# B and C rows in one transfer, dt of the first chunk alone, B of two units from TensorE, and the second half's activations inside the loop

**Profile.** The page is one execution under the profiler, slowest core; times in us unless marked ns, Lnnn a source line. Parts: engine busy times, 40 slices in busy tenths (PEclk is TensorE's granted clock), DMA queues, the critical chain, the costliest instruction groups (busy, mean ns, idle before and its releaser), DMA issues.

```text
span 243.5 us, 3865 instructions; the slowest of 8 cores (238.1 to 243.5 us)
## 1 busy us (share of the span) xinstructions
PE 182.9 (75%) x1130; PEld 163.5 (67%) x1130; DVE 194.4 (80%) x371; ACT 154.4 (63%) x437; POOL 139.6 (57%) x154
## 2 busy tenths in 40 slices
PE   0785042553361699788999999999788699999993
PEld 0544042553251697677988788888687599999993
DVE  2468599999999998777999999999968357566665
ACT  2377899988786868465779786787609722423340
POOL 4200776889996933631977597969862014545500
PEclk9999659555578555979999999999999859999999
DMA  6308997699999999704243802620000000000000
GB/s 157 88 11 171 209 265 230 73 252 311 278 286 239 284 308 289 242 0 90 73 122 24 280 26 34 161 46 22 0 3 1 0 0 24 0 0 3 3 3 22
DMA packets 11205, 28.18 MB, mean 116 GB/s; under 512 B 3344, under 2 KB 5808, under 8 KB 11184
## 3 DMA queue, kind: packets, MB, share of 16 engines
q1 hardware_dynamic: 10576, 26.92, 41.8%
q10 hardware_dynamic: 608, 1.01, 1.8%
HBM read 27.52 MB, written 0.41 MB: 115 GB/s over the span
## 4 chain that ended last, share of the span: by engine, by line
PE 29%; POOL 20%; DVE 16%; issue 16%; DMA 11%; ACT 5%; SPq 0%; POOLq 0%; DVEq 0%; ACTq 0%
DMA Ct<-bc_rows 7%; POOL Ct L462 6%; POOL Bt L451 6%; DVE e L991 6%; PE y_sum L585 5%; PE e L642 3%; PE f L609 3%; PE y_sum L642 3%; PE f L604 3%; ACT W1H L831 3%; PE f L605 3%; POOL S L530 3%; PE f L615 2%; DMA GR<-gate_rows 2%; DMA X<-in_x 2%
## 5 line engine op out<-in xcount | busy, mean ns | idle before, releaser
L585 PE MATMUL y_sum<-Ct,y_order 128*128 128x128 f32 (+1 forms) x280 | 50.3, 343 | 39.4 <-DVE Ct L1001 39.4
L585 PEld LDWEIGHTS y_sum<-Ct,y_order 128*128 128x128 f32 x280 | 47.5, 252 | 43.2 <-DVE Ct L1001 30.5
L795 ACT ACTIVATE e<-CC,absA 128x128 f32<-128x128 f32 x217 | 65.6, 354 | 9.8 <-DVE Ct L1001 8.0
L991 DVE TENSOR_TENSOR_SCAN e<-DD,e 128x774 f32<-128x774 f32 (+1 forms) x34 | 63.6, 1870 | 0.3
L462 POOL TENSOR_TENSOR Ct<-Ct,IV 128x384 f32<-128x384 f32 (+1 forms) x40 | 42.1, 1054 | 17.8 <-ACT IV L809 16.3
L451 POOL TENSOR_TENSOR Bt<-Bt,U 128x384 f32<-128x384 f32 (+1 forms) x39 | 41.4, 1064 | 15.2 <-DMA Bt<-bc_rows 15.2
L615 PE MATMUL f<-h2T,WE 128*128 128x256 f32 x144 | 37.9, 386 | 0.0
L520 POOL TENSOR_TENSOR W1L<-WE,W1H 128x512 fp32r<-128x512 f32 x16 | 20.5, 1283 | 26.4 <-DVE HID L1091 19.8
L867 ACT ACTIVATE S<-f,WE 128x256 f32<-128x256 f32 x36 | 15.1, 470 | 29.4 <-PE f L609 29.4
L809 ACT ACTIVATE IV<-CC,negA 128x256 f32<-128x256 f32 x64 | 28.9, 496 | 0.5 <-ACT gT L849 0.5
L642 PE MATMUL y_sum<-WE,HID 128*128 128x128 f32 x208 | 27.9, 277 | 0.7 <-DVE HID L1086 0.5
(11 more groups left out here) (209 smaller groups left out, 304.3 us busy)
## 6 DMA issues: line engine op xcount, KB each, us to landing
WE<-in_wexp SPq DMA_DIRECT2D x18, 386.0 KB, 15.1
Bt<-bc_rows SPq DMA_DIRECT2D x6, 768.0 KB, 8.1
Ct<-bc_rows SPq DMA_DIRECT2D x6, 768.0 KB, 11.9
Bt<-bc_rows SPq DMA_DIRECT2D x4, 896.0 KB, 14.1
Ct<-bc_rows SPq DMA_DIRECT2D x4, 896.0 KB, 14.8
GR<-gate_rows SPq DMA_DIRECT2D x12, 128.0 KB, 3.5
GR<-gate_rows ACTq DMA_DIRECT2D x1, 512.0 KB, 4.7
cs<-in_consts SPq DMA_DIRECT2D x1, 336.0 KB, 3.9
```

The costliest lines, as they stand in the source:

```text
L585: last = mm(YSA[:, cols], y_order[:, :], Ct[step % CRING][:, j * TB + cols.start:j * TB + cols.stop], start=first and j == 0, stop=False, ...
L795: last = A(eb(i)[:, j * SEG + 1:(j + 1) * SEG].rearrange("p (t w) -> p t w", w=2), c, ACT.Exp, scale=absA[:, n0 + j:n0 + j + 1])
L991: own(V.tensor_tensor_scan(e, DD[i % 2][:, 0:n * SEG], e, 0.0, ALU.subtract, ALU.min))
```

**Timings so far.**

| | before |
|---|---|
| time, median of 3 runs | 243.41 us (242.98 to 245.37) |
| the profiled execution | 245.28 us, span 243.5 us on the slowest core, cores 238.1 to 243.5 |
| busy on the slowest core | PE 182.9, DVE 194.4, ACT 154.4, POOL 139.6 us |
| broadcast rows of B | 6 transfers of 768 KB, 4 of 896 KB, and as many of C |
| chain that ended last | PE 29%, POOL 20%, DVE 16%, issue 16%, DMA 11%, ACT 5% |

**Computes.**

```python
xs = silu(conv(xc))                      # (512, 128), a causal-like convolution of 4 taps
A  = -exp(clip(A_log, -5, 2))            # (128, 32)
Bm = xs @ B_w.T + B_b                    # (512, 32)
Cm = xs @ C_w.T + C_b                    # (512, 32)
dt = clip(softplus(xs @ dt_w.T + dt_b), 0.001, 0.2)
def step(state, inp):                    # over the 512 positions
    A_bar = exp(dt_t[:, :, None] * A)
    B_bar = dt_t[:, :, None] * B_t[:, None, :]
    state = clip(state * A_bar + B_bar * x_t[:, :, None], -10, 10)
    y = einsum('bn,bdn->bd', C_t, state)
y = ys * silu(z);  out = layernorm(y @ out_w.T + out_b + residual)
# then: x + ga * out, layernorm, top-2 of 16 experts and a shared one
```

**Modification.** The rows of B and C lie alternately in DRAM (B of state 0, C of state 0, B of state 1, ...), so that one transfer per step brings both; one ring of three takes them. For that the weights and the bias are interleaved once (`wbc`, and a small matmul with `alternate`). B of units 0 and 1 is spread over the partitions by TensorE from the finished rows. dt of the first chunk goes ahead of the other three, with an exponential, a logarithm and a sum of its own. The activation of half 1 (a silu) is no longer computed ahead of the loop by ScalarE: it is made of a maximum, an exponential, an addition, a reciprocal and a multiplication in units 2 to 4 of half 0, and the rows and dt of half 1 follow in unit 5. `prod` of unit 0 stands behind the scan of unit 2.

```diff
-BRING = CRING = 3
+RING = 3
...
-            out += [("d", u), ("seed", u)]
+            out += [("ub", 1)] * (u == 1) + [("d", u), ("seed", u)]
         else:
             if x is not None:
                 out += [("hid", x)] + [("h11", x + 1)] * (x + 1 < NE)
             out += [("seed", u)]
         if u == 1:
             out += [("ub", 2), ("ub", 3)]
-        elif u != 2 and u + 1 < NU:
+        elif u not in (0, 2) and u + 1 < NU:
             out += [("ub", u + 1)]
+        if u > 2:
+            out += [("prod", u - 1)]
         if u > 1:
-            out += [("prod", 0 if u == 2 else u - 1), ("wc", u)]
+            out += [("wc", u)]
...
-        if k == 0:
-            out += [("load_b", step + BRING - 1)] * (BRING <= step + BRING - 1 < STEPS)
-        if k == KC - 1:
-            out += [("load_c", step + CRING - 1)] * (CRING <= step + CRING - 1 < STEPS)
+        if k == 2:
+            out += [("load_rows", step + RING - 1)] * (RING <= step + RING - 1 < STEPS)
...
-            out += [("prod", 1)]
+            out += [("prod", 0), ("prod", 1)]
...
-    items = [("exp", 0), ("ub", 0), ("steps", 1), ("exp", 1), ("ratios", 0)]
+    items = [("exp", 0), ("ub", 0), ("exp", 1), ("ratios", 0), ("inv", (0, 0))]
     w = EARLY_W
     for u in range(HALF):
-        beside = {0: [("inv", (0, j)) for j in range(SIZES[0])] + [("inv", (1, j)) for j in range(AHEAD)], 4: [("store_rows", 1), ("load_bias", 0)], 6: [("soft", 1)],
-                  7: [("clip", 1)], 8: [("mods", 0), ("sums", 1)], 9: [("guards", 0), ("centre", 1)], 10: [("bias", 0), ("ratios", 1)], 11: [("u", 1)], 12: [("brows", 0)],
+        beside = {0: [("inv", (0, j)) for j in range(1, SIZES[0])] + [("inv", (1, j)) for j in range(AHEAD)], 2: [("xs", 1)], 3: [("xd", 1)],
+                  4: [("load_bias", 0), ("xr", 1)], 5: [("steps", 1)], 6: [("store_rows", 1)], 7: [("soft", 1)],
+                  8: [("clip", 1), ("mods", 0)], 9: [("guards", 0), ("sums", 1)], 10: [("bias", 0), ("centre", 1)], 11: [("ratios", 1), ("u", 1)], 12: [("brows", 0)],
...
-        DT_PS = [EB[1][:, 0:TB], YSA[:, 0:TB]]
-        BC_PS = [EB[1][:, 512:512 + TB], YSA[:, TB:2 * TB]]
-        B0_PS = F[1][:, 0:SIZES[0] * CHUNK]
+        DT0_PS = F[0][:, 0:CHUNK]
+        DT_PS = [EB[1][:, 0:TB], F[0][:, 0:TB]]
+        BC_PS = [EB[1][:, 512:512 + TB], F[0][:, TB:2 * TB]]
+        B_PS = [F[1][:, 0:SIZES[0] * CHUNK], F[2][:, 0:SIZES[0] * CHUNK]]
+        BCB_PS = EB[1][0:2 * N, 1023:1024]
...
-            def rows(step, row0, tile):
+            def load_rows(step):
                 b, g = divmod(step, NG)
                 n0, n = FIRST[g], SIZES[g]
-                r0 = b * 2 * N + row0 + n0
-                src = BCD[r0:r0 + n, :].rearrange("n t -> (n t)")
-                return sp.dma_start(tile[:, 0:n * TB], src.unsqueeze(0).broadcast_to([P, n * TB]))
+                r0 = 2 * (b * N + n0)
+                src = BCD[r0:r0 + 2 * n, :].rearrange("n t -> (n t)")
+                sp.dma_start(BCt[step % RING][:, 0:2 * n * TB], src.unsqueeze(0).broadcast_to([P, 2 * n * TB])
+                             ).then_inc(bc_loaded[step % RING], 16)
...
-            for i in range(BRING):
-                rows(i, 0, Bt[i]).then_inc(b_loaded[i], 16)
-                rows(i, N, Ct[i]).then_inc(c_loaded[i], 16)
+            for i in range(RING):
+                load_rows(i)
             for what, i in items:
-                if what == "load_b":
-                    sp.wait_ge(s("d_done"), KC * (i - BRING + 1))
-                    rows(i, 0, Bt[i % BRING]).then_inc(b_loaded[i % BRING], 16)
-                elif what == "load_c":
-                    sp.wait_ge(s("ysum_done"), i - CRING + 1)
-                    rows(i, N, Ct[i % CRING]).then_inc(c_loaded[i % CRING], 16)
+                if what == "load_rows":
+                    sp.wait_ge(s("ysum_done"), i - RING + 1)
+                    load_rows(i)
...
+            pool.wait_ge(s("ld_c1"), 16)
+            for kind, w in enumerate(("wb", "wc")):
+                gp.tensor_copy(alternate[:, kind::2], cst("ident")[:, kind * N:(kind + 1) * N]).then_inc(s("alternate_ready"), 1)
+                gp.tensor_copy(wbc[:, kind::2], cst(w)[:, 0:N]).then_inc(s("wbc_ready"), 1)
...
+                elif what == "xs":
+                    pool.wait_ge(s("conv_done"), i + 1)
+                    gp.tensor_scalar(om[:, :], blk(XS, i), -80.0, None, ALU.max).then_inc(s("xl_ready"), 1)
+                elif what == "xd":
+                    pool.wait_ge(s("xe_ready"), 1)
+                    gp.tensor_scalar(om[:, :], om[:, :], 1.0, None, ALU.add).then_inc(s("xd_ready"), 1)
+                elif what == "xr":
+                    pool.wait_ge(s("xr_ready"), 1)
+                    gp.tensor_tensor(blk(XS, i), blk(XS, i), om[:, :], ALU.mult).then_inc(s("xs_ready"), 1)
...
+            pe.wait_ge(s("alternate_ready"), 2)
+            pe.wait_ge(s("bcb_set"), 2)
+            mm(BCB_PS, alternate[0:2 * N, :], bcb[0:2 * N, :], start=True, stop=True).then_inc(s("bcb_ps"), 1)
...
-                mm(BC_PS[b][0:N, :], cst("wb")[:, 0:N], cols, start=True, stop=True)
-                mm(BC_PS[b][N:2 * N, :], cst("wc")[:, 0:N], cols, start=True, stop=True).then_inc(s("bc_ps"), 1)
-                mm(DT_PS[b], cst("wdt"), cols, start=True, stop=True).then_inc(s("dt_ps"), 1)
-
-            steps(0)
+                mm(BC_PS[b][0:2 * N, :], wbc[:, :], cols, start=True, stop=True).then_inc(s("bc_ps"), 1)
...
+            pe.wait_ge(s("xs_ready"), 1)
+            pe.wait_ge(s("hT_ready"), 3)
+            pe.wait_ge(s("wbc_ready"), 2)
+            mm(DT0_PS, cst("wdt"), XS[:, 0:CHUNK], start=True, stop=True).then_inc(s("dt_ps"), 1)
+            rows_ps(0)
+            mm(DT_PS[0][:, CHUNK:TB], cst("wdt"), XS[:, CHUNK:TB], start=True, stop=True).then_inc(s("dt_ps"), 1)
             pe.wait_ge(s("xc_ready"), 2)
-            n = SIZES[0]
-            mm(B0_PS, col(B_B).broadcast_to([P, P]), ident[:, 0:n].unsqueeze(2).broadcast_to([P, n, CHUNK]), start=True,
-               stop=False, skip_group_check=True)
-            for j in range(n):
-                last = mm(B0_PS[:, j * CHUNK:(j + 1) * CHUNK], cst("wb")[:, j:j + 1].broadcast_to([P, P]), XS[:, 0:CHUNK],
-                          start=False, stop=j == n - 1, skip_group_check=True)
-            last.then_inc(s("b0_ps"), 1)
-            steps(1)
-            pe.wait_ge(s("ld_m2"), 16)
-            pe.wait_ge(s("hT_ready"), 3)
-            for m, src in enumerate((3, 4)):
-                mm(MODC_PS[:, m:m + 1], wmod_sb[:, src * D:(src + 1) * D], sct[:, 0:1], start=True, stop=True)
-            for m, src in enumerate((2, 5)):
-                last = mm(MODR_PS[:, m * D:(m + 1) * D], sct[:, :], wmod_sb[:, src * D:(src + 1) * D], start=True, stop=True)
-            last.then_inc(s("modr_ps"), 1)
+            pe.wait_ge(s("bc_ready"), 1)
+            for u in range(2):
+                for j in range(SIZES[0]):
+                    last = mm(B_PS[u][:, j * CHUNK:(j + 1) * CHUNK], ident[0:2 * N, 2 * j:2 * j + 1].broadcast_to([2 * N, P]),
+                              BC[:, u * CHUNK:(u + 1) * CHUNK], start=j == 0, stop=j == SIZES[0] - 1, skip_group_check=True)
+                last.then_inc(s("b0_ps"), 1)
+            pe.wait_ge(s("z_ready"), 1)
...
+                elif what == "steps":
+                    pe.wait_ge(s("dtv_ready"), 1)
+                    pe.wait_ge(s("xs_ready"), i + 1)
+                    rows_ps(i)
+                    mm(DT_PS[i], cst("wdt"), blk(XS, i), start=True, stop=True).then_inc(s("dt_ps"), 1)
...
-            xs(0)
+            act.wait_ge(s("conv_done"), 1)
+            A(blk(XS, 0), blk(XS, 0), ACT.Silu).then_inc(s("xs_ready"), 1)
             act.wait_ge(s("inp_ps"), 3)
             A(ZG[:, :], Z_PS[:, :], ACT.Silu, bias=col(IN_B + 1)).then_inc(s("z_ready"), 1)
-            xs(1)
             nc.scalar.preload_act_table_set("natural_log_exp_and_others")
             act.wait_ge(s("abs_in"), 1)
             own(A(absA[:, :], absA[:, :], ACT.Exp))
-            soft(0)
+            soft(1, slice(0, CHUNK))
             own.wait()
             own(A(negA[:, :], absA[:, :], ACT.Identity, scale=-1.0))
+            soft(2, slice(CHUNK, TB))
...
-                        act.wait_ge(s("ub0_done"), 1)
+                        act.wait_ge(s("ub0_done"), 2)
                     elif i > 2:
                         act.wait_ge(s("prod_done"), eb_before(i) + 1)
-                    act.wait_ge(s("c_ready"), b + 1)
+                    act.wait_ge(s("c_ready"), b + 1 + (i > 0))
...
+                elif what == "xs":
+                    act.wait_ge(s("xl_ready"), 1)
+                    A(om[:, :], om[:, :], ACT.Exp, scale=-1.0).then_inc(s("xe_ready"), 1)
...
+            dve.wait_ge(s("bcb_ps"), 1)
+            own(V.tensor_copy(bcb2[0:2 * N, :], BCB_PS))
...
-            conv(0)
+            conv(0, range(KW))
             dve.wait_ge(s("xc_ready"), 2)
-            conv(1)
-            steps(0)
```

(138 more changed lines are left out.)

21 lines of the change are left out of this document (7 added, 14 removed).

**Forecast.** The broadcast rows set the pace first, then VectorE in the scan's first half. Unit 4 1.9 us later, loop work 1.4 and small matmul 0.2 sum to 3.5 us, taken as 2.9: 246.3 us, range 242.0 to 249.5.

**After the run.** Run time went up by 2.9%.

| | before | changed |
|---|---|---|
| time, median of 4 runs | 243.63 us | 251.5 us (248.53 to 261.17) |
| ratio of the two | | 1.029 (1.017 to 1.041) |
| span of the profiled execution, slowest core | 243.5 us | 250.1 us |
| spans, median of cores 0 to 3, of cores 4 to 7 | 240.3, 240.4 us | 244.8, 244.6 us |
| busy, slowest core | PE 182.9, DVE 194.4, ACT 154.4, POOL 139.6 | PE 185.7, DVE 198.0, ACT 155.1, POOL 141.5 us |

The changed kernel is 3% slower. Each ratio in this document compares the fast runs of a kernel with the fast runs of the kernel before that were taken with them (one of the four runs of the changed kernel was slow: 261.17 us, with the cores of one die longer at a lower granted clock), so it is not the quotient of the two medians.

A forecast was written before the change was run, and what follows sets the result against it.

The forecast's parts named there:

- The late rows: Unit 2: B of step 0, joined with C, lands at about 29.05 us; multiplication by u starts then instead of about 26.6.
- From the rows to unit 4: Units 2 to 4: about 8.9 us after the landing, unit 4's product at about 37.9 us against 36.01, 1.9 later.
- The gain of the early start: Prologue: VectorE's 1.71 us idle before unit 1's product goes, first exponentials some 2 us earlier; end unmoved if unit 2 waits.
- VectorE's added work in the loop: Loop, where VectorE is full: half 1's two PSUM reads (0.48 us each) and a reciprocal (about 0.4) add 1.4 us.
- Some is absorbed in half 1: Half 1: part of the 3.5 us sum is absorbed, so 2.9 us is taken.
- The small matmul ahead of the input projection: In front of the input projection: the small matmul may cost 0.2 us.
- The way to the other side: Step 0's joint transfer lands at 26 us, not 29: unit 4 starts 1 us earlier, kernel ends at about 241.5 us.

**Why the prediction had the sign right and the size wrong.**

The prediction said 246.3 us (242.0 to 249.5), slower; measured were 251.5 us, 3% slower. Two causes make up the measured loss, and they nearly add up: the rows of B and C in one transfer, and half 1's preparation (activation, rows and dt) inside the loop. With B and C in two transfers again the kernel took 247.99 us (ratio 1.018), with all of half 1's preparation put back early 245.87 us (1.013), with both 244.09 us (1.004), against 1.029 for the change. The start of the last scan (median of 8 cores) is 5.7 us later than before for the change, and 3.3, 2.2 and 0.9 us later for these three. So the larger cause is half 1's preparation inside the loop (3.5 of 5.7 us when it is undone first, 2.4 when second), and the joint transfer is the other (2.4 or 1.3 us). The intervals of the times overlap from one step to the next; the split rests on the traces.

By those starts the change lost 1.9 us up to scan 3, where the prediction had 1.9; 3.0 us from scan 3 to scan 7, where it had 1.4; and 1.3 us from scan 7 to scan 15, where it had nothing. Half 1 gave 0.5 us back, where it had 0.6.

**The late rows: right.** The prediction took it that B of step 0, now in one transfer with C, would be there when C had been, at 29.05 us, and that unit 2 would wait for it. On the slowest core it was there at 29.40 us, and VectorE waited 4.65 us in unit 2. The lead of 1.4 and 2.4 us at scans 0 and 1 had gone at scan 2 (-0.1 us).

**From the rows to unit 4: right.** It counted 8.9 us from the landing to unit 4's product, with the exponentials of unit 3 behind the y product of unit 0, and so 37.9 us against 36.01 before. The trace has 38.60 us, 9.2 us behind the landing, with 1.43 us of VectorE waiting for just those exponentials. The gain of the early start goes here even when B comes in time: with transfers apart and half 1 early, scan 2 started 2.7 us earlier than before and scan 3 0.3 us later. On five of the eight cores the y product of unit 0 waited there for the rows of C, on the three others it was held behind scan 2.

**VectorE's added work in the loop: this is the step that failed.** It was put at 1.4 us: two reads of PSUM at 0.48 us, and a reciprocal at about 0.4 us, which is what an ordinary pass over 256 elements takes here. The reciprocal took 1.74 us. "VectorE: DVE Perf Modes" in the Trainium skill ("First, the fixed hardware budget") says that Reciprocal runs as an iterative divide with a repeat count of 8. The trace agrees in kind: 1.74 us against 0.41 us for the multiply-add of 128x256 in the same kernel, 4.2 times as long. The two reads took the 0.95 us that was put down for them, but on five of the eight cores VectorE waited 0.96 to 1.00 us in front of them. From scan 3 to scan 7 the change lost 3.4 to 3.5 us on these five cores, the slowest among them, and 2.5 us on the other three, not 1.4; with half 1's preparation early it lost nothing there.

**The wait in front of the reads was not in the sum.** In the changed kernel the input of TensorE's matmuls for half 1 comes from a chain of ScalarE, GpSimd, VectorE (the reciprocal) and GpSimd again. On the slowest core TensorE was through with its y sums and waited another 0.59 us for the last link. The four matmuls then took 2.23 us and VectorE waited 0.97 us; on core 0 they took 1.25 us and VectorE did not wait. Why TensorE ran them at different speeds stays open: the granted clock on record was 1.00 (2.4 GHz) on both cores between 41 and 44 us.

Taking the activation out of the loop alone gained nothing in the time: with the silu alone ahead of the loop the kernel took 251.31 us (1.033). Then TensorE's order set the wait. The matmuls stood directly behind 12 matmuls of the y sums (2.93 us), which could start only when VectorE had made the y product of unit 3. VectorE came earlier and waited 1.95 us in place of 0.97 on the slowest core. With the silu ahead, the reads and their wait delayed scan 5 by 2.4 us with joint and by 2.2 us with separate transfers. With the reads one unit later in the changed kernel no core waited, which was worth 1.0 us on the five cores that had waited and 0.1 us on the others, too little to show in the time.

**"Some is absorbed in half 1": about as put down, but a loss ahead of it was missing.** Between scan 15 and the last scan, 0.6 to 0.8 us came back on six of the eight cores, the slowest among them, and nothing on two; no run shows that the change is what brought it back, as other kernels gained or lost up to 2 us there on single cores. What was not foreseen is the 1.3 us between scan 7 and scan 15, still in half 0. Even with both causes undone 1.0 us is lost there, 0.8 of it in units 9 to 12. On core 6 GpSimd waits there 0.76 us for ScalarE's read of the modulation, whose matmuls the change moved from ahead of the loop to unit 8, and VectorE then waits 1.22 us for GpSimd, where it waited 0.44 before. That this is the cause is read from the trace; it was not tried by moving those matmuls back.

**The small matmul ahead of the input projection: 0.2 us put down, nothing found.** The first copy of the projection starts at 10.95 us on ScalarE, at 10.98 before.

**The way to the other side did not come.** It needed the joint rows at 26 us. Three of the eight cores had them at about that time (25.89, 25.96 and 26.26 us), five at 27.79 to 29.40, and the time is that of the slowest core. Even those three started scan 3 0.1 to 0.8 us later than the same cores did before.

What stays open: the reciprocal alone was not taken out of the changed kernel, so its share is read from the traces: from scan 3 to scan 4 every core of the changed kernel lost 1.7 us, and with the silu ahead of the loop none did. Nor was the y product of unit 0 put back ahead of scan 2. By the trace of the kernel with transfers apart and half 1 early that could help three of the eight cores, by some 0.6 us on core 6 (an estimate: the exponentials started at 29.39 us, and the first of GpSimd's three products from 27.22 us on must have ended at about 28.2).

**What to carry to other kernels.**

Work moved out of a prologue into a loop whose engine is full can cost its whole length and the wait for its operands, unless it is put where that engine waits anyway. Here the two reads of half 1 delayed the scans by 0.8 to 2.8 us in unit 5, with their wait, and by nothing that lasted in unit 1, in front of the wait for the rows. Joining two transfers makes the first user wait for both: here GpSimd had B at 29.40 instead of 24.67 us. When an operand of a moved read comes from another in-order engine, look at what stands ahead of it there: taking away work in front of such a read may only turn it into a wait.

**What the runs showed of the hardware that was not expected.**

A reciprocal of 128x256 f32 on VectorE took 1.74 us:

```profile
13.43 0.41 DVE L940 TENSOR_SCALAR XS<-XC,cs 128x256 f32<-128x256 f32 x1
...
39.87 1.74 DVE L1042 RECIPROCAL om<-om 128x256 f32<-128x256 f32 x1
```

The multiply-add of that size took 0.41 us, and 0.48 us with a tensor as its second operand (L943). And the transfers themselves got lighter: the main queue moved the same 26.92 MB in 9136 packets instead of 10576, and their time was 34.2% of the 16 engines' span instead of 41.8%:

```profile
q1 hardware_dynamic: 9136, 26.92, 34.2%
```

Over all eight traces it was 34.2% to 37.0% with joint and 39.4% to 42.8% with separate transfers. None of it was seen to come back as time.
